# Side steps of VectorE and ScalarE one score interval later, and maxima of two heads in turn

### What is the reference?

```python
# layer 0: Q, K rotated; only keys 0..50 and 256..511 count
scores = jnp.einsum('bhqd,bhkd->bhqk', Q, K) / np.sqrt(hd)
scores = jnp.where(cam[None, None, None, :], scores, neg)
probs = jax.nn.softmax(scores, axis=-1)
out = jnp.einsum('bhqk,bhkd->bhqd', probs, V)
out = out.transpose(0, 2, 1, 3).reshape(B, T, D) @ wo.T
# layer 1: all 512 keys
q = (x @ wq.T + bq).reshape(B, S, H, Hd).transpose(0, 2, 1, 3)
...
weights = jax.nn.softmax(scores, axis=-1)
out = jnp.einsum('bhqk,bhkd->bhqd', weights, v)
return out.transpose(0, 2, 1, 3).reshape(B, S, D) @ wo.T + bo
...
x = _layernorm(x + attention(x))     # then x = _layernorm(x + ffn(x)), in both layers
```

### What does the change do?

A function `lagged` makes a second list out of the plan: from the first score on, every step that is neither a score nor a maximum is held back until one more score has passed. VectorE and ScalarE walk through this list with LAG = 1; TensorE, GpSimd and the queues keep the plan. The order of the maxima changes as well: in place of the four query tiles of one head after another, a query tile of the odd head and the same tile of the even head of a pair take turns. The number of maxima in a round is made even (layer 0: 4, 6, 6 in place of 5, 5, 6; layer 1 keeps 4).

```diff
--- before.py
+++ after.py
@@ -46,6 +46,7 @@
 SCORE_N, MAX_N = 2, 3
 HSLOTS = 4
 CSLOTS = 4
+LAG = 1
 MOE_ORDER = [(0, 0), (0, 1), (0, 2), (1, 0), (0, 3), (1, 1), (1, 2), (1, 3)] + \
     [(n, blk) for n in range(2, GROUPS) for blk in range(B)]
 
@@ -132,7 +133,7 @@
             side = [[step for step in part if 0 <= step[1] < B and step not in taken] for part in slots[r](b)]
             if b == B - 1:
                 side[2] += ahead.get(r, [])
-            units = maxima(64 * b + lead + 64 * r // rounds, 64 * b + lead + 64 * (r + 1) // rounds)
+            units = maxima(64 * b + lead + 2 * (32 * r // rounds), 64 * b + lead + 2 * (32 * (r + 1) // rounds))
             before = [("pv", (b * rounds + r - 1) // rounds, (r - 1) % rounds)] if b or r else []
             plan += [("score", b, 4 * r)] + units[0:1] + side[0] + [("score", b, 4 * r + 1)] + units[1:2] + side[1]
             plan += [("score", b, 4 * r + 2)] + units[2:3] + before + [("score", b, 4 * r + 3)] + units[3:4] + side[2] + units[4:]
@@ -145,6 +146,29 @@
 def group_end(n):
 
     return G_CH * (max(k for k, (g, _) in enumerate(MOE_ORDER) if g == n) + 1)
+
+
+def lagged(plan, n):
+
+
+    scores = [i for i, step in enumerate(plan) if step[0] == "score"]
+    out, held = plan[:scores[0]], []
+    for step in plan[scores[0]:]:
+        if step[0] == "score":
+            out += [other for left, other in held if left == 0]
+            held = [(left - 1, other) for left, other in held if left]
+            out.append(step)
+        elif step[0] == "max":
+            out.append(step)
+        else:
+            held.append((n, step))
+    return out + [other for _, other in held]
+
+
+def max_unit(n):
+
+    h = 2 * (n // 8) + 1 - n % 2
+    return h, n // 2 % NT
 
 
 def misc_uses(plan):
@@ -320,6 +344,7 @@
             L = Phase()
             L.n, L.rope, L.per_quad, L.rounds = n, r, per_quad, 4 * per_quad
             L.plan = attention_plan(per_quad, r)
+            L.late = lagged(L.plan, LAG)
             L.use = misc_uses(L.plan)
             L.misc_ready = sem(f"l{n}_misc_ready")
             L.max_ready = sem(f"l{n}_max_ready")
@@ -613,7 +638,7 @@
                 nc.scalar.activation(c_t[blk % 3][:], spread_b[blk][0:E_N, :], ACT.Copy).then_inc(moe.ct_done, 1)
 
             def attention(L):
-                for kind, b, j in L.plan:
+                for kind, b, j in L.late:
                     step = (kind, b, j)
                     if kind == "xt":
                         u = L.use[step]
@@ -954,7 +979,7 @@
                         last.then_inc(L.misc_read[u % 2], 1)
                     if kind == "max":
                         n = 64 * b + j
-                        h, qt, par = j // NT, j % NT, b % 2
+                        (h, qt), par = max_unit(j), b % 2
                         dve.wait_ge(L.max_ready, n + 1)
                         first = L.col_at[0]
                         V.reduce_max(mx[:, par, qt, h:h + 1], max_b[n % MAX_N][:, first:], AX).then_inc(L.max_done, 1)
@@ -1189,7 +1214,7 @@
                         last.then_inc(L.misc_ready, 1)
                     if kind == "max":
                         n = 64 * b + j
-                        h, qt = j // NT, j % NT
+                        h, qt = max_unit(j)
                         if j % 32 == 0:
                             pe.wait_ge(L.stacked[j // 32], 16 * STACK_N * (b + 1))
                         if n >= MAX_N:
```

### What does the profiler show before the change?

How to read it: one execution, slowest core, us unless ns; L and a number is a source line. 1 busy time by engine, 2 the same in 40 slices (tenths; PEclk the granted TensorE clock), 3 DMA queues, 4 the chain that set the end, 5 groups by cost and what they waited for, 6 DMA issues and landing times.

```text
span 1360.5 us, 16280 instructions
## 1 busy us (share of the span) xinstructions
PE 1201.4 (88%) x5872; PEld 774.2 (57%) x5872; DVE 821.2 (60%) x1674; ACT 480.2 (35%) x866; POOL 178.9 (13%) x121
## 2 busy tenths in 40 slices
PE   5689899999867899999999998677999999889996
PEld 1243343434436788888888887433444334368885
DVE  3565576663766766665665656465677767644444
ACT  0024444544332322222222222104565646743221
POOL 5421132210113001110110100500000000110000
PEclk9668999976668999999999998758898979999999
DMA  6530323331011232222222211164425144000000
GB/s 220 94 63 29 68 47 63 64 48 36 1 39 57 79 118 91 95 63 97 91 62 96 62 63 31 40 116 92 64 63 94 51 82 121 2 0 17 1 16 31
DMA packets 51600, 87.35 MB, mean 64 GB/s; under 512 B 11168, under 2 KB 20928, under 8 KB 50112
## 3 DMA queue, kind: packets, MB, share of 16 engines
q1 hardware_dynamic: 51520, 86.32, 25.9%
HBM read 68.57 MB, written 17.72 MB: 63 GB/s over the span
## 4 chain that ended last, share of the span: by engine, by line
PE 70%; DVE 13%; DMA 5%; issue 3%; SPq 3%; POOL 3%; ACT 2%; DVEq 0%; POOLq 0%; ACTq 0%
PE bank L1271 22%; PE bank L1280 13%; PE bank L1218 8%; PE bank L1233 8%; PE bank L1158 6%; PE bank L1199 4%; DMA ks<-park 4%; DVE mx L960 3%; SPq L492 2%; PE bank L1183 2%; PE bank L1262 2%; PE bank L1243 1%; DMA park<-st_lo 1%; DVE stats L760 1%; PE bank L1105 1%
## 5 line engine op out<-in xcount | busy, mean ns | idle before, releaser
L960 DVE TENSOR_REDUCE mx<-bank 128x1 f32<-128x307 f32 (+1 forms) x512 | 271.8, 576 | 110.1 <-PE bank L1199 108.7
L669 ACT ACTIVATE probs<-bank 128x512 f32<-128x512 f32 (+1 forms) x448 | 248.2, 593 | 198.1 <-PE bank L1218 195.1
L1199 PE MATMUL bank<-ks,qs 48*128 48x308 f32 (+1 forms) x512 | 195.2, 463 | 38.1 <-DMA ks<-park 21.4
L1218 PE MATMUL bank<-qs,ks 64*128 64x512 f32 (+1 forms) x448 | 184.6, 522 | 17.6 <-ACT probs L669 17.6
L1218 PEld LDWEIGHTS bank<-qs,ks 64*128 64x128 f32 (+1 forms) x448 | 70.4, 191 | 189.5 <-ACT probs L669 117.9
L1271 PE MATMUL bank<-x_th,m_hi 128*128 128x512 f32 x384 | 153.0, 398 | 6.7 <-DVE prod L1025 6.7
L710 ACT ACTIVATE silu<-bank 128x512 f32<-128x512 f32 x96 | 57.4, 598 | 282.7 <-PE bank L1271 282.7
L1271 PE MATMUL bank<-x_th,m_lo 128*128 128x512 f32 x384 | 152.1, 396 | 0.0
L1271 PE MATMUL bank<-x_tl,m_hi 128*128 128x512 f32 x384 | 150.7, 392 | 0.0
L1199 PEld LDWEIGHTS bank<-ks,qs 48*128 48x128 f32 x512 | 101.1, 219 | 83.0 <-DVE mx L960 44.0
L1025 DVE TENSOR_TENSOR prod<-bank,silu 128x512 f32<-128x512 f32 x96 | 66.2, 690 | 123.1 <-PE bank L1271 123.1
(11 more groups left out here) (166 smaller groups left out, 1676.4 us busy)
## 6 DMA issues: line engine op xcount, KB each, us to landing
qs<-park SPq DMA_DIRECT2D x96, 128.0 KB, 4.3
c_wide<-park_c SPq DMA_DIRECT2D x64, 192.0 KB, 2.8
m_raw<-in_moe SPq DMA_DIRECT2D x8, 1152.0 KB, 6.7
c_wide<-park_c SPq DMA_DIRECT2D x64, 128.0 KB, 2.9
park<-st_hi SPq DMA_DIRECT2D x24, 256.0 KB, 2.0
park<-st_lo SPq DMA_DIRECT2D x24, 256.0 KB, 2.3
ks<-park SPq DMA_DIRECT2D x48, 128.0 KB, 7.5
c_wide<-park_c SPq DMA_DIRECT2D x64, 64.0 KB, 2.7
```

Of the source, the lines that this page charges most:

```text
L669: nc.scalar.activation(probs[0:n, s % P_RING, :], score_b[s % SCORE_N][0:n, :], ACT.Exp, scale=HD ** -0.5).then_inc(L.exp_done, 1)
L960: V.reduce_max(mx[:, par, qt, h:h + 1], max_b[n % MAX_N][:, first:], AX).then_inc(L.max_done, 1)
L1199: mm(max_b[n % MAX_N][:, first:], qs[b % 2][rows, h // 2, qt * P:(qt + 1) * P], ks[b % 2][rows, h // 2, first:], start=True, stop=True).th ...
L1218: mm(score_b[s % SCORE_N][0:n, :], ks[b % 2][rows, h // 2, at:at + n], qs[b % 2][rows, h // 2, :], start=True, stop=True).then_inc(L.score ...
```

### How fast was the old version?

| | |
|---|---|
| time, median of 3 | 1351.99 us (1351.29 to 1354.18) |
| profiled execution | 1362.26 us, span 1360.5 us |
| busy in the span | TensorE 88%, VectorE 60%, ScalarE 35%, GpSimd 13% |
| mean granted TensorE clock | 0.899 |
| chain that ended last | TensorE 70%, VectorE 13%, DMA 5% |
| second scores L1218 | 448 matmuls in the records, busy 184.6 us |
| first scores L1199 | 512 matmuls, busy 195.2 us |
| row maxima L960 | 512, 576 ns each, busy 271.8 us |
| exponentials L669 | 448 in the records, 593 ns each, busy 248.2 us |

### What did the forecast say?

In the two attention stages TensorE's order was taken to set the pace. Alternation -26, later head copies +18 and VectorE's earlier maxima -3 summed to -11 us: 1341 us predicted, range 1320 to 1362.

### What happened to the run time?

The edit cost 0.72% of the run time.

The changed kernel takes 1364.73 us (median of 19, 1354.42 to 1376.51) where the kernel before takes 1355.68 us in the same comparison (1346.56 to 1371.84): a ratio of 1.0072, 95% interval 1.0047 to 1.0098. It is slower by about 10 us. Some executions of a kernel fall into a slower state with a lower granted clock; they count in the medians and ranges here, but not in the ratios. The profiled executions have spans of 1370.3 and 1360.5 us. Each took about 7 us more than the median of its kernel (1372.09 and 1362.26 us), so their difference can be compared with that of the medians, but each is one execution.

A forecast was written before the change was run, and what follows sets the result against it.

The forecast's parts named there:

- -26 for the alternation: Both attention stages: alternating heads shortens bursts of two scores and two maxima, 23 us in layer 1, 9 in layer 0, four fifths counted.
- -3 for VectorE: Layer 0: VectorE reducing maxima ahead of a side step frees their banks earlier, about 3 us less.
- +18 for the copy: ScalarE's copy of finished heads: about 0.8 us more waiting, for all 15 transposes of layer 1 and half the others, 18 us more.
- three of four bursts of layer 1 as long: Layer 1: 96 of 128 bursts long before, all short after, at 0.24 us each: 23 us.
- 23 less a fifth: Layer 1: 23 us from shorter bursts, about four fifths taken because rounds without a side step wait for the exponentials anyway.
- 9 less a fifth: Layer 0: 48 rounds with 308-column maxima at half the price, estimated 9 us, of which about four fifths was taken.
- the ways to come out slower: All 30 head copies cost 0.8 us, other evictions delay exponentials, clock falls: about 1366 us; chance of any slower result 0.24.
- The last part: In the way to slower: the added waits lower the granted clock, as in the stretch at 0.55; no separate size given.

### Why was the prediction wrong?

**The main cause.** The change is slower by 0.72% because ScalarE's copy of the finished heads out of the pv bank came one exponential too late, and TensorE, whose next side step transposes that copy, stood still for it. With this copy alone put back into its place in the changed kernel, the ratio to the kernel before went from 1.0072 to 0.9965, about 14 us (9 to 20 with both intervals). In the same pair TensorE's recorded waits for the copy fell from 19.6 to 3.7 us, 15.9 us less; in the kernel before they were 3.1. A round (from one start of the products to the next) of layer 1 whose only side step is these transposes takes 3.25 us with the copy in its place and 3.98 us with it late, where maxima stand in it and their heads alternate.

**Four steps add up to the measured time.** Each of these steps changes one thing more, and each size is the ratio of two neighbours. The alternating maxima, with their even counts, took 9 us off (ratio 0.9933). VectorE late as well took off 5 more (0.9898), which is within the noise. ScalarE late in all but the copy added 9 (0.9965; 2 to 16 with both intervals). The copy late as well added 14 (1.0072). The sum is 9 to 10 us slower. The prediction had -26 for the alternation, -3 for VectorE, +18 for the copy and nothing for ScalarE's other steps, in sum 11 us faster.

**The step that failed is the size of the first term.** It expected 26 us from alternating the heads of the maxima, and the alternation alone, with no engine late, measured 9 us (0.9933, interval 0.9898 to 0.9969, so 4 to 14 us). That is 17 of the 21 us between forecast and result.

- *The mechanism was right.* Matmuls on different halves of the rows run at the same time. A burst of two scores and two maxima behind a side step starts its pairs together in the changed kernel:

```profile
987.12 0.50 PE L1243 MATMUL bank<-qs,ks 64*128 64x512 f32 x1
987.12 0.50 PE L1224 MATMUL bank<-ks,qs 48*128 48x512 f32 x1
987.46 0.39 PE L1243 MATMUL bank<-qs,ks 64*128 64x512 f32 x1
987.47 0.40 PE L1224 MATMUL bank<-ks,qs 48*128 48x512 f32 x1
987.79 1.07 PE L1258 MATMUL bank<-probs,v_aug 128*32 128x512 f32 x8
```

  From 987.12 to 987.79 it takes 0.67 us. The Trainium skill, page "TensorE: Matmul & The Clock Gate", in "Part 3: Packing small matmuls — row/col tiling", says that an array addressed in tiles can run several matmuls at the same time; this trace agrees, with starts 0.01 us apart or less in each pair.
- *The count was wrong.* The prediction took three of four bursts of layer 1 as long, 96 of 128, at 0.24 us each. By the code it is one of two. A round of layer 1 has the four maxima of one head. The burst behind the side step holds the second and third of them, so both are of one head. The burst behind the products holds the last of one head and the first of the next, so these alternated before the change too. The timelines between 960 and 1150 us bear this out: the bursts behind a side step shrank, most often from 0.90 us to 0.66 or 0.67 (the kernel before, the alternation alone), while of the 34 behind the products 17 took 0.66 to 0.68 us before and 19 with the alternation.
- *Rounds that have no maxima were counted.* By the plan the 212 maxima left to layer 1's rounds end after 53 of 64 rounds, those of layer 0 after 39 of 48. The later rounds without a side step, but for the last, take 3.1 us in both kernels. There TensorE's loads wait for the exponentials, as in this stretch of the last rounds (1150 to 1175 us) with the alternation alone:

```profile
PEld bank L1243 <- ACT probs L694: 14.9, 22, 1.0
```

  In the 53 rounds with maxima the gain is about 0.23 us each: rounds with other side steps went from 4.5 to 4.3 us, with transposed heads from 3.5 to 3.25, and of the eight without a side step five went from 3.33 to 3.10 and three stayed at 3.10. That makes some 12 us for layer 1, where the prediction had 23 less a fifth. What layer 0 gained, for which it had 9 less a fifth, stays open: the profiled pair gives 7.3 us, but at a granted clock of 0.87 against 0.83, and the 9 us for the whole kernel leave little for it.

**A term was missing.** The sum had nothing for ScalarE's other late steps (copies of projections, transposed outputs and clamped parts); they stood only among the ways to come out slower. They cost about 9 us: the changed kernel with the copy put back has a ratio of 0.9965, the kernel with VectorE alone late 0.9898. Which of them it is stays open. In the profiled executions of these two, layer 0 took 282.90 and 276.50 us and layer 1 254.50 and 254.30.

**The late copy was seen, and its price was about right.** The prediction put it at 0.8 us for one round, one score matmul and one exponential more; a wait of TensorE for it grew from 0.2 to 1.0 us, and the round from 3.25 to 3.98 us. It charged 18 us, all 15 transposes of layer 1 (12 us) and half of those of layer 0 (6 us). Between the kernel with the copy put back and the changed kernel, TensorE's waits for it grew by 9.7 us in layer 1 (1.9 to 11.6) and by 6.2 in layer 0 (1.8 to 8.0). A kernel with VectorE and, of ScalarE's steps, only the copy late took a ratio of 1.0113, about 29 us above VectorE alone late. That is no measure of this term: there other steps of ScalarE go ahead of the copy, and in layer 0 the waits for it were 15.3 us in place of 8.0.

**VectorE's lag was at most a small gain.** With VectorE alone late the ratio was 0.9898, against 0.9933 with no engine late: 5 us, with intervals that overlap. The prediction had 3.

**The clock, and the 1366 us.** The prediction's way to a slower kernel ended at 1366 us, and the measured time is 1364.73. That the two are so close is in part luck. Of its parts, the other late copies did cost time, but not every one of the 30 copies of the heads cost 0.8 us, and the alternation was small by itself. The last part, that the added waits lower the granted clock, is not shown. In the rounds of layer 0 the clock was 0.83 before and 0.79 in the changed kernel, but with the lag alone it was 0.87 and with ScalarE alone late 0.86, each with as much waiting for the copy (8.5 and 8.9 us) as in the changed kernel (8.0). Over all executions the median clock of the whole kernel was 0.903 in the changed kernel and 0.907 in the kernel before (beside the other experiments). How much of the time lies in this was not separated.

### What carries over to other kernels?

A lag that frees one in-order engine from waiting takes the slack from whoever waits for that engine. Ask for each held-back step who reads its result next and how long after. TensorE already waited 0.2 us for ScalarE's copy in the kernel before, so one exponential ahead of it showed in full, while holding back VectorE's steps cost nothing that could be measured. Hold back steps one by one by this measure, not all by one rule. Moving one step back or forth in an in-order list also moves what stands around it: the kernel meant to have only the copy late had it later than the change itself. And when matmuls are made to overlap, go through the order burst by burst first: some already overlap, and count only those in which TensorE itself, and not the exponentials, sets the end.

### What did the runs show of the hardware?

A TENSOR_SCALAR of VectorE from and to SBUF took three times its usual time while GpSimd worked. The clamp of the rotated parts, which takes 414 to 597 ns in the kernel before, took 1.37 us in this place of the changed kernel:

```profile
205.96 1.27 POOL L602 TENSOR_TENSOR x_nat<-x_nat,o_raw 128x512 f32<-128x512 f32 x1 [1.17 <-DVE o_raw L1014]
206.14 1.37 DVE L922 TENSOR_SCALAR roped<-rot 128x512 f32<-128x512 f32 x1
```

The add of GpSimd began 0.18 us before it, and the clamp ended 0.28 us after the add. The Trainium skill, page "SBUF — State Buffer", section "Who interferes with whom", says that a tensor_scalar of VectorE can enter a mode that takes the port pair it shares with GpSimd, and that whichever of the two issues first then blocks the other for its whole instruction. The trace agrees. Each of the five kernels with VectorE late had two such clamps (1353 to 1371 ns). The kernel before, the alternation alone and ScalarE alone late had none above 600 ns: VectorE's lag moved the clamp under the add.
